# A small load in four strided parts, two spreads on GpSimd and two mix arrays on ScalarE

**Profile.** The page is one execution under the profiler, slowest core; times in us unless marked ns, Lnnn a source line. Parts: engine busy times, 40 slices in busy tenths (PEclk is TensorE's granted clock), DMA queues, the critical chain, the costliest instruction groups (busy, mean ns, idle before and its releaser), DMA issues.

```text
span 109.9 us, 2652 instructions
## 1 busy us (share of the span) xinstructions
PE 52.0 (47%) x1236; PEld 43.7 (40%) x1236; DVE 93.9 (85%) x65; ACT 13.8 (13%) x18; POOL 7.2 (7%) x12
## 2 busy tenths in 40 slices
PE   0087000000069967000029995502989705998771
PEld 0085000000069956000029994401646305988550
DVE  0269949899898957989899999999999999999941
ACT  4269993000000000000000000100000000001000
POOL 8900000000000000000000000020000000001020
PEclk9999999999999999755555599975599985589999
DMA  4999999999999999999999999999999999999500
GB/s 66 382 417 473 417 425 455 388 462 425 417 455 388 461 425 410 453 388 421 425 429 425 412 425 408 425 435 417 412 412 412 412 412 402 396 398 381 192 1 1
DMA packets 6458, 42.20 MB, mean 384 GB/s; under 512 B 784, under 2 KB 2320, under 8 KB 4144
## 3 DMA queue, kind: packets, MB, share of 16 engines
q1 hardware_dynamic: 6368, 41.95, 92.5%
q10 hardware_dynamic: 80, 0.10, 0.4%
HBM read 42.04 MB, written 0.00 MB: 383 GB/s over the span
## 4 chain that ended last, share of the span: by engine, by line
DMA 55%; PE 24%; DVE 12%; SPq 3%; issue 3%; ACT 0%
DMA raw<-wfts 45%; PE acc L372 11%; PE acc L362 11%; DMA raw<-bfts 10%; DVE raw L299 9%; SPq L205 3%; DVE raw L308 3%; SPq L203 1%; PE p_x L398 0%; PE p_l1w L354 0%; PE p_x L405 0%; DVE mixed L322 0%; ACT b_sums L259 0%; PE p_y L412 0%; DVE y_out L330 0%
## 5 line engine op out<-in xcount | busy, mean ns | idle before, releaser
L308 DVE STREAM_TRANSPOSE raw<-raw 128x2560 f32<-128x2560 f32 x16 | 44.6, 2824 | 6.1 <-DMA raw<-wfts 6.1
L299 DVE STREAM_TRANSPOSE raw<-raw 128x2560 f32<-128x2560 f32 (+6 forms) x36 | 45.2, 1325 | 0.2 <-DMA raw<-bfts 0.2
L362 PE MATMUL acc<-raw,w_diag 128*32 128x128 f32 x640 | 23.0, 314 | 37.5 <-DVE raw L308 34.8
L362 PEld LDWEIGHTS acc<-raw,w_diag 128*32 128x32 f32 x640 | 21.7, 129 | 38.7 <-issue 24.2
L372 PE MATMUL acc<-raw,w_diag 128*32 128x128 f32 (+3 forms) x528 | 23.3, 339 | 11.5 <-DVE raw L299 10.3
L372 PEld LDWEIGHTS acc<-raw,w_diag 128*32 128x32 f32 x528 | 17.1, 127 | 17.1 <-DVE raw L299 11.5
L254 ACT COPY w_diag<-w_cols 32x640 f32<-32x640 f32 x8 | 10.4, 1344 | 1.1 <-DVE w_cols L277 1.1
L257 ACT COPY w_sums<-acc 128x256 f32<-128x256 f32 x1 | 0.4, 372 | 53.4 <-PE acc L362 53.4
L228 POOL TENSOR_TENSOR mixed<-w_sums,mix 128x256 f32<-128x256 f32 x1 | 0.7, 728 | 65.7 <-ACT w_sums L257 65.7
L272 DVE COPY to_all<-small 32x128 f32<-32x128 f32 x1 | 0.7, 710 | 4.9 <-DMA small<-params 4.9
L224 POOL MEMSET w_diag<- 128x5120 f32 x1 | 4.4, 4354 | 0.0
(11 more groups left out here) (46 smaller groups left out, 14.6 us busy)
## 6 DMA issues: line engine op xcount, KB each, us to landing
raw<-wfts SPq DMA_DIRECT2D x7, 2560.0 KB, 30.9
raw<-bfts SPq DMA_DIRECT2D x9, 1280.0 KB, 20.8
raw<-bfts SPq DMA_DIRECT2D x6, 640.0 KB, 15.1
raw<-wfts SPq DMA_DIRECT2D x2, 1280.0 KB, 7.5
raw<-bfts SPq DMA_DIRECT2D x4, 480.0 KB, 17.4
raw<-bfts SPq DMA_DIRECT2D x4, 320.0 KB, 15.0
raw<-bfts SPq DMA_DIRECT2D x4, 240.0 KB, 12.2
raw<-bfts SPq DMA_DIRECT2D x4, 160.0 KB, 9.3
```

The lines of the kernel that those rows point to most:

```text
L299: return nc.vector.transpose(part, part)
L308: nc.vector.transpose(part, part).then_inc(rows_turned, 1)
L362: done = nc.tensor.matmul(acc[0][j * Q:(j + 1) * Q, group * HALF_T * Q:(group + 1) * HALF_T * Q], w_diag[:, b].rearrange("p q s o -> p (q ...
```

**Timings so far.**

| | before |
|---|---|
| time, median of 3 runs | 111.49 us (111.42 to 111.89) |
| the profiled execution: its time, its span | 111.68 us, 109.9 us |
| DVE busy | 93.9 us, 85% |
| PE busy | 52.0 us, 47% |
| ACT busy | 13.8 us, 13% |
| POOL busy | 7.2 us, 7% |
| moved by the transfers | 42.20 MB, mean 384 GB/s |
| `small`: 92.8 KB, from issue to landing | 4.2 us |

**Computes.**

```python
w = jnp.einsum('bf,of->bo', wfts, ft_w) + ft_b          # wfts (1024, 5120), ft_w (4, 5120)
b = jnp.einsum('bf,of->bo', bfts, ft_w) + ft_b          # bfts (1024, 5120)
acc = stm * jnp.concatenate([w, b], axis=1) + (1.0 - stm) * jnp.concatenate([b, w], axis=1)
l1_x = jnp.clip(acc, 0.0, 1.0)                          # stm (1024, 1)
l2_x = jnp.clip(jnp.einsum('bi,oi->bo', l1_x, l1_w) + l1_b, 0.0, 1.0)
return jnp.einsum('bi,oi->bo', l2_x, l2_w) + l2_b       # l1_w (8, 8), l2_w (1, 8)
```

**Change tried.**

`small` is loaded by four transfers instead of one, each of eight partitions that lie four apart, and all that waits for it waits for the four. `to_quarters` and `stm_by_tile` are made on GpSimd, behind its zeroing of `w_diag`, instead of VectorE. The two `mix` arrays are made by ScalarE as activations with a scale and a bias from `cols`, behind its eight copies into `w_diag`, instead of on VectorE.

```diff
--- before.py
+++ after.py
@@ -56,6 +56,8 @@
 
 (S_W, S_EYE, S_SIGN, S_OFF, S_NEG, S_REST, S_L2W, S_L2B, S_STM, S_TILE, S_QUARTER, S_L1W, S_L1B, S_FTB,
  S_END) = np.cumsum([0, W_BLOCKS * Q, Q, 1, 1, 1, 1, 1, 1, Q, TILES, NQ, HID, HID, OUT1]).tolist()
+SMALL_STEP = 4
+SMALL_IN = 16 * SMALL_STEP
 
 C_SEL, C_SIGN, C_OFF, C_NEG, C_REST, C_L2W, C_L2B, C_MASK, C_END = np.cumsum(
     [0, Q, 1, 1, 1, 1, 1, 1, PAIRS]).tolist()
@@ -222,6 +224,12 @@
 
             nc.gpsimd.memset(part_row[:], 1.0 / NQ).then_inc(row_set, 1)
             nc.gpsimd.memset(w_diag[:], 0.0).then_inc(diag_zeroed, 1)
+            pool.wait_ge(diag_zeroed, 1)
+            pool.wait_ge(small_in_place, SMALL_IN)
+            nc.gpsimd.tensor_copy(to_quarters[:], small[:, S_QUARTER:S_QUARTER + NQ].rearrange(
+                "k (j q i) -> k j q i", j=1, i=1).broadcast_to([Q, NQ, NQ, HID])).then_inc(stm_set, 1)
+            nc.gpsimd.tensor_tensor(stm_by_tile[:], stretch(small[:, S_TILE:S_TILE + TILES], Q),
+                                    repeat(small[:, S_STM:S_STM + Q], TILES), ALU.mult).then_inc(stm_set, 1)
 
             pool.wait_ge(mix_ready, 2)
             pool.wait_ge(w_copied, 1)
@@ -240,8 +248,9 @@
 
         @block.scalar
         def _(act):
-            act.dma_start(small[:], small_in).then_inc(small_in_place, 16)
-            act.wait_ge(small_in_place, 16)
+            for p in range(SMALL_STEP):
+                act.dma_start(small[p::SMALL_STEP], small_in[p::SMALL_STEP]).then_inc(small_in_place, 16)
+            act.wait_ge(small_in_place, SMALL_IN)
             nc.scalar.copy(to_pairs[:], stretch(eye[0:PAIRS, 0:PAIRS], HID)).then_inc(to_pairs_set, 1)
             nc.scalar.copy(l1w_all[:], repeat(small[0:HID, S_L1W:S_L1W + HID], PAIRS)).then_inc(layers_set, 1)
             nc.scalar.copy(l1b_all[:], repeat(small[0:1, S_L1B:S_L1B + HID], PAIRS)).then_inc(layers_set, 1)
@@ -252,6 +261,12 @@
                 diag = w_diag[q * Q:(q + 1) * Q, :, q].rearrange("p (c b) s o -> p c b s o", c=W_SPLIT)
                 for s in range(2):
                     nc.scalar.copy(diag[:, :, :, s], w_cols[:].rearrange("p b o c -> p c b o")).then_inc(w_ready, 1)
+
+            act.wait_ge(stm_spread, 1)
+            act.wait_ge(cols_ready, 1)
+            for side, (times, plus) in enumerate(((C_SIGN, C_OFF), (C_NEG, C_REST))):
+                nc.scalar.activation(mix[side][:], p_stm[:, 0:N], mybir.ActivationFunctionType.Identity,
+                                     bias=cols[:, plus:plus + 1], scale=cols[:, times:times + 1]).then_inc(mix_ready, 1)
 
             act.wait_ge(unit_done, 2)
             nc.scalar.copy(w_sums[:], acc[0][:, 0:N]).then_inc(w_copied, 1)
@@ -268,23 +283,13 @@
 
         @block.vector
         def _(dve):
-            dve.wait_ge(small_in_place, 16)
+            dve.wait_ge(small_in_place, SMALL_IN)
             nc.vector.tensor_copy(to_all[:], repeat(eye, NQ)).then_inc(to_all_set, 1)
-            nc.vector.tensor_copy(to_quarters[:], small[:, S_QUARTER:S_QUARTER + NQ].rearrange(
-                "k (j q i) -> k j q i", j=1, i=1).broadcast_to([Q, NQ, NQ, HID])).then_inc(stm_set, 1)
-            nc.vector.tensor_tensor(stm_by_tile[:], stretch(small[:, S_TILE:S_TILE + TILES], Q),
-                                    repeat(small[:, S_STM:S_STM + Q], TILES), ALU.mult).then_inc(stm_set, 1)
             nc.vector.transpose(w_cols[:].rearrange("p b o c -> p (b o c)"),
                                 small[:, S_W:S_W + W_BLOCKS * Q]).then_inc(w_turned, 1)
             dve.wait_ge(cols_spread, 1)
             nc.vector.tensor_copy(cols[:], p_cols[:, 0:C_END]).then_inc(cols_ready, 1)
-            dve.wait_ge(stm_spread, 1)
             dve.wait_ge(cols_ready, 1)
-            nc.vector.tensor_scalar(mix[0][:], p_stm[:, 0:N], cols[:, C_SIGN:C_SIGN + 1], cols[:, C_OFF:C_OFF + 1],
-                                    ALU.mult, ALU.add).then_inc(mix_ready, 1)
-            nc.vector.tensor_scalar(mix[1][:], p_stm[:, 0:N], cols[:, C_NEG:C_NEG + 1], cols[:, C_REST:C_REST + 1],
-                                    ALU.mult, ALU.add).then_inc(mix_ready, 1)
-
             mask = cols[:, C_MASK:C_MASK + PAIRS]
             whole = [P, PAIRS, HID]
             dve.wait_ge(l1_turned, 1)
@@ -332,7 +337,7 @@
 
         @block.tensor
         def _(pe):
-            pe.wait_ge(small_in_place, 16)
+            pe.wait_ge(small_in_place, SMALL_IN)
             pe.wait_ge(to_all_set, 1)
             nc.tensor.matmul(p_cols[:, 0:C_MASK], to_all[:].rearrange("k a m -> k (a m)"),
                              small[:, S_EYE:S_EYE + C_MASK], start=True, stop=True)
```

**Effect.** New time over old: 0.9974, so close to no change.

The kernel went from 111.51 to 111.26 us (medians of 22 runs each); the ratio is 0.9974, 95% interval 0.9965 to 0.9983. It is 0.25 us faster, small but clear of noise.

The account below looks back on a forecast made before the run. It took the last wfts tile's landing plus unchanged VectorE turns as the bound. On 111.49 us it added 0 from VectorE's relief, 0 from later preparation and 0 to +0.2 us from more transfers: likeliest 111.5 us, range 111.1 to 112.0.

Parts of the forecast that it names:

- The bound: Whole kernel: time is the landing of the last wfts tile (chain until 54.19 us) plus turns the change leaves alone.
- VectorE's relief: Before VectorE's first turn: to_quarters, stm_by_tile and mix arrays leave VectorE, some 2 us of work; worth 0.
- A later preparation: Ahead of VectorE's first turn: small up to 1.2 us later, turn at 8.5 to 10.5 us, absorbed by waits; 0.
- between 0 and +0.2 us from more transfers beside the stream: In the wfts stream: more transfers beside it add between 0 and 0.2 us to 111.49 us.
- The way to the slower side: wfts transfers: three extra issues and packets delay them, unabsorbed; 112.7 us at full 3 x 0.41 us.

**Why the prediction was wrong, and where it was right.**

The prediction was 111.5 us, between 111.1 and 112.0, and its sum allowed for no change or up to 0.2 us more. Measured were 111.51 before and 111.26 after, 0.25 us less and clear of noise. That the time lies in the range is the range's width: the only term of the sum that was not 0 had the wrong sign.

**The bound was read rightly.** It said that the time is the landing of the last wfts tile plus turns that the change leaves alone. In the two traces that landing moved from 54.19 to 53.98 us, and what lies behind it took the same time within 0.1 us.

**VectorE's relief was worth 0, as said.** With the moves to GpSimd and ScalarE alone, the small array in one load, the kernel took 111.46 us against 111.45. VectorE began its first turn 0.60 us sooner, at 8.52 us instead of 9.12, and waited for the second tile 1.90 us instead of 1.38.

**A later preparation was absorbed, as said, but it was much later than said.** The prediction gave the last part of the small array at most 1.2 us more, from three issues at 0.41 us, and the first turn 8.5 to 10.5 us. The array was there at 9.52 us instead of 4.94, and the first turn came at 12.61 us. Strided issues took 1.22 us for the first and about 0.63 for the others, and the packets of a later load stand beside a stream in full flow. VectorE's waits for wfts shrank from 6.1 to 2.9 us and nothing reached the end. There was not much left: where one load was issued so late that the first turn came at 16.22 us, no wait for wfts remained.

**The step that failed is the term "between 0 and +0.2 us from more transfers beside the stream".** The prediction gave no source for it and took it that four loads could only cost more than one. The term was -0.25 us. What a load costs the stream depends on which rows of the small array, and with them which partitions, it takes. Added six times to the kernel before, from 9.5 us on, the same array cost 0.70 us each time in one piece (115.83 us against 111.64) and 0.42 us as four loads of eight partitions four apart (114.15 us). The difference, 0.28 us for one load, is near the measured gain of 0.25 us; with the load split four apart and nothing else changed the kernel took 111.26 us against 111.45. In the stream itself, as the mean landing of the last wfts tile shows it, six loads in one piece cost 0.66 us each and four apart 0.24, about their bytes (0.22 us). As four loads of eight neighbouring partitions, alike in number, bytes and engines, the array cost 1.12 us each time (118.21 us against 111.48), and with its own load in that form the kernel took 111.74 us against 111.64. **So the main cause of the gain is that the small load, four partitions apart, hinders the wfts stream less:** with six added loads of that form the transfers kept 429 GB/s between 16 and 40 us, as without them, and a wfts packet its 766 ns; with six in one piece they fell to 395 GB/s and 833 ns. Whether the written partitions or the rows read do this stays open.

**The way to the slower side** that the prediction named, issues that push the wfts transfers back, did not occur. The later issues of wfts did take longer (0.54 us against 0.43 at the median), but the last of them was out at 5.3 us, and the last wfts tile still landed 0.21 us earlier.

What could have been seen before: three of the small array's 32 packets took 569 to 619 ns in the trace of the kernel before, where 118 ns is the median. The price itself needed a run: with the one load issued at 5.6 us instead of 0.7, the second wfts transfer landed 0.57 us earlier, for a load that is 0.22 us in bytes.

**What to carry to other kernels.**

Where a stream of 128-partition transfers bounds the kernel, a small load beside it has two prices: its bytes on the busiest engine, and what it costs the others. Try a load whose rows lie as they do for each engine in the big transfers, here eight at a time, four apart; splitting alone does not help, as neighbours cost the most of the three forms. It pays only where the waits behind the small load have room, because it lands later (here by 4.6 us). And moving work off a busy engine is worth nothing ahead of a wait that absorbs it.

**What the runs showed of the hardware that was not expected.**

- Issuing a load of strided partitions is dearer than one of neighbours: 1.22 us for the first and some 0.63 for the others, against a median of 0.38 us. SyncE's issues at the same time lengthened from a median of 0.43 to 0.54 us (before, then after; min/median/max ns):

```profile
L205 SPq DMA_DIRECT2D raw<-wfts x7: 423/432/707, 1.6 to 4.9; - x7
```

```profile
L207 SPq DMA_DIRECT2D raw<-wfts x7: 487/538/666, 1.6 to 5.3; - x7
```

- A copy of 32 x 128 on VectorE took 0.71 us before and 0.21 us after. Before, it ran from 4.94 to 5.65 us, while GpSimd zeroed `w_diag` until 5.57; with only the moves to GpSimd and ScalarE made it ran from 4.88 to 5.65 us, again to the end of the zeroing; after, the zeroing was long over. The Trainium skill ("SBUF — State Buffer", section "Who interferes with whom") says that a copy on VectorE can take a pair of ports that GpSimd shares, which whoever issues first holds for its whole instruction; by that rule the trace agrees, 0.5 us that here lay off the path.
- Two of the 16 completion updates of the last wfts tile come 1.2 to 1.6 us behind the rest (53.80 and 54.19 us, the others by 52.61). With six loads added four apart, one such laggard stood in each group of eight (53.64 and 56.75 us). In the trace of before, the queue of instruction loads has two packets of 16 kB, at 37.7 and 44.2 us, that took 1.1 us each. The wfts tile that landed at 40.3 us on the mean has one laggard and the next tile two. Where the small array was loaded late, those packets came at 41.8 and 48.4 us, and the tile of 40.3 us has no laggard, the next tile one. That each packet holds up one engine, and so sets when VectorE's unbroken stretch begins, fits both but was not tested.
